# LSTM recurrence of a four-layer kernel: the 512 steps written out on three engines in place of 16 loop turns of 32 steps

## The chip, the core and the metric

The kernel runs on one core of one Trainium2 chip. The time is the device time in microseconds (us), from three runs of the kernel. PE is TensorE's matmul track, PEld its weight loads, DVE VectorE, ACT ScalarE, POOL GpSimd and SP SyncE. A q behind a name (PEldq, ACTq, DVEq) is that engine's sequencer, the part that reads the instructions and runs those that need no arithmetic unit: branches, register additions, separate semaphore waits.

## What is computed

Four layers, each a recurrence over time (the conditioning) and then a feed-forward part whose result is added to x. x has batch 8, 512 time steps and 256 features. The change concerns the recurrence of the last layer, an LSTM with 256 hidden units:

```python
xW = jnp.einsum('ntd,dg->ntg', x, Wx) + b
c0 = jnp.zeros_like(h0)

def step(carry, xw_t):
    prev_h, prev_c = carry
    A = xw_t + prev_h @ Wh
    i = jax.nn.sigmoid(A[:, 0:Hdim])
    f = jax.nn.sigmoid(A[:, Hdim:2 * Hdim])
    o = jax.nn.sigmoid(A[:, 2 * Hdim:3 * Hdim])
    g = jnp.tanh(A[:, 3 * Hdim:4 * Hdim])
    next_c = f * prev_c + i * g
    next_h = o * jnp.tanh(next_c)
    return ((next_h, next_c), next_h)
```

A step needs the state of the step before, so the 512 steps run one after another. The other layers are a plain tanh recurrence and a quantised feed-forward part (layer 0), a GRU with a mixture of experts (layer 1), a tanh recurrence with a mixture of experts (layer 2), and behind the LSTM a mixture of 16 experts that picks 64 tokens each.

## The kernel before, in words

`program` runs the stages one after another, with all engines meeting between two of them. `lstm_scan` (L240) is one stage. Everything is kept transposed: features on the 128 partitions, in two halves m = 0 and 1, and the 8 batch entries on the free axis.

The recurrent weight is split into two float16 parts, and so is the state: `hi` is the state rounded to float16 and `lo` the rest. A step on PE is 64 matmuls of 128 x 8 in `recur` (L315): 4 gates, 2 halves of the output, 2 halves of the state, 2 parts of the weight, hi and lo. They add into PSUM sums that already hold x @ Wx + b for the step. These sums are made for a block of 16 steps at a time, by `project` (L293), while the block before is worked through: 24 pieces per block (16 of x times the weight, in float32, which are two PE instructions each, and 8 of the bias), one or two at the end of each step (L343). `p` says which of two sets of PSUM banks is in use.

The order within a step is set by semaphores alone. PE waits for `hi` and `lo` of each half (L324 to L332) and tells ACT when the i, f and g sums of a half are whole, and then the o sums. ACT (L360 to L371) takes, for m = 0 and then m = 1, a sigmoid over i and f (L362) and a tanh over g (L364); then for each m the sigmoid of o (L368) and the tanh of the cell (L371), which waits for DVE. DVE (L394 to L414) makes, for each m, f times cell (L397), i times g (L399) and their sum, the cell (L402); then for each m the state as float16 into `hi` (L408), as float32 into a ring (L410), and the difference into `lo` (L413). Some of its waits (L396, L407, L412) are instructions of their own, since an arithmetic instruction carries one wait. After 16 steps DVE copies the ring's half into `cT`, the output of the stage (L415).

PE, ACT and DVE each run this as a loop of their own of 16 turns (`hinted_loop`, L94, a loop on one engine with a hint ahead of the branch back), each turn being 2 x 16 steps written out. So the wait values (q + 1, q + 2) and the columns of x and cT are computed in registers from the turn number i. The trace shows for this: one register addition per step on each engine (put down to L324, L370 and L411), an address computation four times a turn for L298 and twice for L415, and at the end of each turn an addition, a COMPARE_BRANCH and, at the head of the next, a BRANCH_PREFETCH_HINT and the recomputation of i (put down to L308 on PE, L355 on ACT, L389 on DVE). In the last turn PE projects a block beyond the last step, for which x has padding; nobody reads it.

Layer 0's and layer 2's recurrences are loops of the same kind. Layer 1's steps (L1315 and its neighbours on DVE) are written out over all 512 steps.

Of the kernel before, what the change touches and what calls it, by code (L numbers as in the profile page):

```python
# [93 lines left out]
def hinted_loop(nc, eng, n):  # L94

    return nc.Fori(0, n, engines=bass.OrderedEngineSet([eng.engine]), hint_back_edge=True)
# [143 lines left out]
def lstm_scan(nc, sem, xT, cT, ident, Wx, Wh, bias, h0):  # L240

    STEPS = 16
    COLS = STEPS * B
    PAIRS = T // (2 * STEPS)
# [3 lines left out]
    with ExitStack() as ctx:  # L248
# [26 lines left out]
        pieces = [(g, m, k) for g in range(4) for m in range(KC) for k in range(KC + 1)]  # L275
        block = ctx.enter_context(nc.Block())

        @block.sync
        def _(sp):
            sp.dma_start(brow[:], bias.unsqueeze(0).broadcast_to([THIRD * 3, 4 * D])).then_inc(b_loaded, 16)  # L280
            sp.dma_start(wx[:], chunks(Wx)).then_inc(loaded, 16)
            sp.dma_start(wh[:], chunks(Wh)).then_inc(loaded, 16)
            sp.dma_start(ring[:, 1, :, COLS - B:], chunks(h0)).then_inc(loaded, 16)

        @block.tensor
        def _(pe):
            def cols(g, m):
                return slice((GATES[g] * KC + m) * P, (GATES[g] * KC + m + 1) * P)

            def sums(p, g, m):  # L290
                return pre_o[p][m][:, 0, :] if g == O_ else pre_ifg[p][m][:, g, :]

            def project(p, base, piece):  # L293
                g, m, k = piece
                out = sums(p, g, m)
                first = k == 0 and g in (I_, O_)
                if k < KC:
                    nc.tensor.matmul(out, wx[:, k, cols(g, m)], xT[:, k, bass.ds(base, COLS)],  # L298
                                     start=first, stop=False, skip_group_check=True)
                else:  # L300
                    nc.tensor.matmul(out, b3[:, cols(g, m)], ones[:], start=first, stop=False,
                                     skip_group_check=True)

            pe.wait_ge(scaled, 1)
            for piece in pieces:
                project(0, 0, piece)
            pe.wait_ge(split, 1)
            with hinted_loop(nc, pe, PAIRS) as i:  # L308
                for p in range(2):
                    for s in range(STEPS):  # L310
                        at = s * B
                        q = i * (2 * STEPS) + (p * STEPS + s)
                        j = (s + 1) % 2

                        def recur(m, k, state, gates):  # L315

                            for g in gates:
                                for part in reversed(range(PARTS)):
                                    last = nc.tensor.matmul(sums(p, g, m)[:, at:at + B], wp[:, part, k, cols(g, m)],  # L319
                                                            state[j][:, k], start=False, stop=True,  # L320
                                                            skip_group_check=True)
                            return last

                        pe.wait_ge(hi_ready[0], q + 1)  # L324
                        recur(0, 0, hi, (I_, F_, G_))
                        recur(1, 0, hi, (I_, F_, G_))
                        pe.wait_ge(lo_ready[0], q + 1)
                        recur(0, 0, lo, (I_, F_, G_))
                        pe.wait_ge(hi_ready[1], q + 1)
                        recur(0, 1, hi, (I_, F_, G_))  # L330
                        recur(1, 0, lo, (I_, F_))
                        pe.wait_ge(lo_ready[1], q + 1)  # L332
                        recur(0, 1, lo, (I_, F_, G_)).then_inc(ifg_pre[0], 1)
                        recur(1, 0, lo, (G_,))
                        recur(1, 1, hi, (I_, F_, G_))
                        recur(1, 1, lo, (I_, F_, G_)).then_inc(ifg_pre[1], 1)
                        for m in range(KC):
                            for k in range(KC):
                                for state in (hi, lo):
                                    last = recur(m, k, state, (O_,))  # L340
                            last.then_inc(o_pre[m], 1)

                        for piece in pieces[s * len(pieces) // STEPS:(s + 1) * len(pieces) // STEPS]:  # L343
                            project(1 - p, i * (2 * COLS) + (p + 1) * COLS, piece)

        @block.gpsimd
        def _(pool):
# [2 lines left out]
        @block.scalar  # L350
        def _(act):
            act.preload_act_table(ACT.Sigmoid)
            act.wait_ge(scaled, 1)
            back = scale_register(nc, "l3_back", col[:, 3:4])
            with hinted_loop(nc, act, PAIRS) as i:  # L355
                for p in range(2):
                    for s in range(STEPS):
                        at = s * B
                        q = i * (2 * STEPS) + (p * STEPS + s)
                        for m in range(KC):  # L360
                            act.wait_ge(ifg_pre[m], q + 1)
                            nc.scalar.activation(s_if[m][:], pre_ifg[p][m][:, I_:F_ + 1, at:at + B], ACT.Sigmoid,  # L362
                                                 scale=back).then_inc(if_done[m], 1)
                            nc.scalar.activation(s_g[m][:], pre_ifg[p][m][:, G_, at:at + B], ACT.Tanh,  # L364
                                                 scale=back).then_inc(g_done[m], 1)
                        for m in range(KC):
                            act.wait_ge(o_pre[m], q + 1)
                            nc.scalar.activation(s_o[m][:], pre_o[p][m][:, 0, at:at + B], ACT.Sigmoid,  # L368
                                                 scale=back).then_inc(o_done[m], 1)
                            act.wait_ge(cell_ready[m], q + 2)  # L370
                            nc.scalar.activation(tc[m][:], cell[m][:], ACT.Tanh).then_inc(tc_done[m], 1)  # L371

        @block.vector
        def _(dve):
# [9 lines left out]
            for m in range(KC):  # L384
# [1 line left out]
                nc.vector.tensor_copy(hi[1][:, m], last).then_inc(hi_ready[m], 1)  # L386
                dve.wait_ge(hi_ready[m], 1)
                nc.vector.tensor_tensor(lo[1][:, m], last, hi[1][:, m], ALU.subtract).then_inc(lo_ready[m], 1)
            with hinted_loop(nc, dve, PAIRS) as i:  # L389
                for p in range(2):  # L390
                    for s in range(STEPS):
                        q = i * (2 * STEPS) + (p * STEPS + s)
                        j = s % 2
                        for m in range(KC):  # L394
                            dve.wait_ge(cell_ready[m], q + 1)
                            dve.wait_ge(if_done[m], q + 1)  # L396
                            nc.vector.tensor_tensor(fc[m][:], s_if[m][:, F_], cell[m][:], ALU.mult)  # L397
                            dve.wait_ge(g_done[m], q + 1)
                            nc.vector.tensor_tensor(ig[m][:], s_if[m][:, I_], s_g[m][:],  # L399
                                                    ALU.mult).then_inc(fresh_done[m], 1)  # L400
                            dve.wait_ge(fresh_done[m], q + 1)
                            nc.vector.tensor_tensor(cell[m][:], fc[m][:], ig[m][:],  # L402
                                                    ALU.add).then_inc(cell_ready[m], 1)
                        for m in range(KC):
                            this = ring[:, p, m, s * B:(s + 1) * B]
                            dve.wait_ge(o_done[m], q + 1)
                            dve.wait_ge(tc_done[m], q + 1)  # L407
                            nc.vector.tensor_tensor(hi[j][:, m], s_o[m][:], tc[m][:], ALU.mult  # L408
                                                    ).then_inc(hi_ready[m], 1)
                            nc.vector.tensor_tensor(this, s_o[m][:], tc[m][:], ALU.mult).then_inc(h_ready[m], 1)  # L410
                            dve.wait_ge(hi_ready[m], q + 2)  # L411
                            dve.wait_ge(h_ready[m], q + 1)  # L412
                            nc.vector.tensor_tensor(lo[j][:, m], this, hi[j][:, m], ALU.subtract  # L413
                                                    ).then_inc(lo_ready[m], 1)  # L414
                    nc.vector.tensor_copy(cT[:, :, bass.ds(i * (2 * COLS) + p * COLS, COLS)], ring[:, p, :, :])  # L415
# [2045 lines left out]
```

## Time and profile before

| | us |
|---|---|
| median of 3 runs | 5717.36 |
| lowest, highest | 5716.53, 5729.44 |
| the profiled execution's own time | 5721.61 |
| its span in the profile | 5719.9 |
| LSTM stage, first recurrent matmul to the last copy | 3954.2 to 5270.5 |
| PE busy in the whole span | 4727.6 (83%) |
| DVE busy | 2503.7 (44%) |
| ACT busy | 1576.7 (28%) |

The mean granted clock of PE over the span is 0.742, where 1 is 2.4 GHz and 0.5 is 1.2 GHz. The profile is of one execution. Times in it are microseconds from the start of the span, if ns isn't said. In a timeline's row the second number is the length and the bracket at its end the idle time of that engine before it, with what ended it; "issue" there is time in which the engine waited for nothing that the profile shows. Instructions of the sequencers aren't counted as busy.

### The profile page before, as it was taken

The numbers are of one execution on the slowest core, as the hardware profiler recorded it, in microseconds if no ns is written. First come the engines' busy times: TensorE is split into PE (matmuls) and PEld (weight loads), VectorE is DVE, ScalarE is ACT, GpSimd is POOL, SyncE is SP. The second block draws the span as 40 slices with busy tenths as digits, with TensorE's granted clock in tenths as the row PEclk, the third lists the DMA queues.
The fourth block names the chain that finished last, engine by engine and source line by source line (L and its number), as shares of the span: only waits on it lengthen the run. The fifth ranks groups of instructions, "written<-read, shape, count | busy, mean of one in ns | idle before, by whom it ended". The sixth has DMA issues, their size and how long they took to land. (4 is left out here: it accounts for less than half of the span.)

```text
span 5719.9 us, 207392 instructions
## 1 busy us (share of the span) xinstructions
PE 4727.6 (83%) x84926; PEld 3971.0 (69%) x84934; DVE 2503.7 (44%) x13908; ACT 1576.7 (28%) x9151; POOL 609.6 (11%) x593
## 2 busy tenths in 40 slices
PE   6775568999999998699998269965999999998566
PEld 5774147888888887588886246644888888887233
DVE  1114854455555553244444222225555555555211
ACT  2221222333333332122221011101444444443111
POOL 0000000111111112100010310013000000000144
PEclk6555665899999999699999579985555555555788
DMA  0000010344334445300000122222000000000243
GB/s 35 3 2 17 0 47 3 119 139 137 126 132 147 138 139 180 128 2 2 2 2 10 52 69 65 65 59 86 4 4 4 4 4 4 4 4 4 72 88 75
DMA packets 140979, 311.43 MB, mean 54 GB/s; under 512 B 17508, under 2 KB 109956, under 8 KB 124506
## 3 DMA queue, kind: packets, MB, share of 16 engines
q0 software_dynamic: 41856, 188.63, 10.6%
q1 hardware_dynamic: 93128, 104.96, 5.9%
q8 instruction: 681, 11.16, 0.8%
q10 hardware_dynamic: 5138, 5.25, 0.3%
q14 instruction: 176, 1.44, 0.1%
HBM read 238.61 MB, written 63.71 MB: 53 GB/s over the span
## 5 line engine op out<-in xcount | busy, mean ns | idle before, releaser
L319 PE MATMUL l_ifg<-l_hi,l_wp 128*128 128x8 f16 x12288 | 559.5, 169 | 38.8 <-issue 32.5
L319 PE MATMUL l_ifg<-l_lo,l_wp 128*128 128x8 f16 x12288 | 566.8, 169 | 3.3 <-DVE l_lo L413 3.3
L319 PEld LDWEIGHTS l_ifg<-l_hi,l_wp 128*128 128x128 f16 x12288 | 450.8, 105 | 142.2 <-DVE l_hi L408 104.0
L319 PEld LDWEIGHTS l_ifg<-l_lo,l_wp 128*128 128x128 f16 x12288 | 460.7, 105 | 4.7 <-DVE l_lo L413 4.7
L362 ACT ACTIVATE l_s_if<-l_ifg 128x16 f32<-128x16 f32 x1024 | 189.4, 185 | 698.2 <-PE l_ifg L319 636.1
L1017 PE MATMUL l_ps_h<-l_rowsT,l_wbuf 128*128 128x128 f32 x1920 | 343.3, 298 | 23.3 <-issue 15.6
L397 DVE TENSOR_TENSOR l_fc<-l_s_if,l_cell 128x8 f32<-128x8 f32 x1024 | 172.0, 168 | 395.7 <-ACT l_s_if L362 395.7
L298 PE MATMUL l_ifg<-x_T,l_wx 128*128 (+1 forms) x792 | 302.2, 487 | 21.9 <-DVE l_wx L382 21.9
L1027 PE MATMUL l_ps_y<-l_wbuf,l_hid 128*128 128x256 f32 x960 | 299.4, 408 | 8.0 <-DVE l_y L1233 8.0
L1017 PEld LDWEIGHTS l_ps_h<-l_rowsT,l_wbuf 128*128 128x128 f32 x1920 | 271.3, 196 | 34.4 <-issue 19.7
L118 PE MATMUL l_pre<-l_hi,l_wp 128*128 128x8 f16 x4096 | 196.2, 171 | 105.8 <-ACT l_hi L211 105.8
L1611 DVE TENSOR_TENSOR l_lo<-l_ring,l_hi 128x16 f16<-128x16 f32 x512 | 111.8, 218 | 378.8 <-ACT l_ring L1555 373.6
L118 PEld LDWEIGHTS l_pre<-l_hi,l_wp 128*128 128x128 f16 x4096 | 165.0, 107 | 144.9 <-ACT l_hi L211 138.3
L234 DVE TENSOR_TENSOR l_lo<-l_ring,l_hi 128x16 f16<-128x16 f32 x512 | 89.8, 175 | 397.8 <-ACT l_ring L212 397.8
L319 PE MATMUL l_o<-l_hi,l_wp 128*128 128x8 f16 x4096 | 263.3, 168 | 0.0
L319 PE MATMUL l_o<-l_lo,l_wp 128*128 128x8 f16 x4096 | 263.3, 168 | 0.0
L1315 DVE TENSOR_TENSOR l_rh_hi<-l_r,l_ring 128x16 f16<-128x16 f32 x512 | 90.0, 176 | 370.0 <-ACT l_r L1133 365.5
L1554 ACT ACTIVATE l_hi<-l_ps_pre 128x16 f16<-128x16 f32 x512 | 94.3, 184 | 535.3 <-PE l_ps_pre L118 535.3
L1101 ACT ACTIVATE l_hid<-l_ps_h,l_wbuf 128x128 f32<-128x128 f32 x480 | 176.5, 368 | 205.9 <-PE l_ps_h L1017 181.4
L371 ACT ACTIVATE l_tc<-l_cell 128x8 f32<-128x8 f32 x1024 | 214.3, 209 | 62.0 <-DVE l_cell L402 12.7
L319 PEld LDWEIGHTS l_o<-l_hi,l_wp 128*128 128x128 f16 x4096 | 230.7, 104 | 0.0
L319 PEld LDWEIGHTS l_o<-l_lo,l_wp 128*128 128x128 f16 x4096 | 230.7, 104 | 0.0
(400 smaller groups left out, 11203.2 us busy)
## 6 DMA issues: line engine op xcount, KB each, us to landing
l2e_w<-in_L_ffn_W_dram SPq DMA_DIRECT2D x21, 1024.0 KB, 13.5
l_rows<-l_expert_in SPq DMA_DIRECT2D x120, 128.0 KB
l_expert_out<-l_y SPq DMA_DIRECT2D x120, 128.0 KB
l3e_w<-in_L_ffn_w_dram SPq DMA_DIRECT2D x48, 256.0 KB, 3.5
expert_in<-l2r_zeros SPq DMA_DIRECT2D x1, 5124.0 KB
l2e_rows<-expert_in SPq DMA_DIRECT2D x7, 732.0 KB
expert_out<-l2e_y ACTq DMA_DIRECT2D x7, 732.0 KB
x_T<-in_xT_dram SPq DMA_DIRECT2D x1, 4096.0 KB, 13.4
```

The source lines that it names most:

```text
L118: last = nc.tensor.matmul(out, w[:, part, k, cols], state[:, k], start=False, stop=True, skip_group_check=True)
L298: nc.tensor.matmul(out, wx[:, k, cols(g, m)], xT[:, k, bass.ds(base, COLS)], start=first, stop=False, skip_group_check=True)
L319: last = nc.tensor.matmul(sums(p, g, m)[:, at:at + B], wp[:, part, k, cols(g, m)], state[j][:, k], start=False, stop=True, skip_group_chec ...
L362: nc.scalar.activation(s_if[m][:], pre_ifg[p][m][:, I_:F_ + 1, at:at + B], ACT.Sigmoid, scale=back).then_inc(if_done[m], 1)
L371: nc.scalar.activation(tc[m][:], cell[m][:], ACT.Tanh).then_inc(tc_done[m], 1)
L397: nc.vector.tensor_tensor(fc[m][:], s_if[m][:, F_], cell[m][:], ALU.mult)
L1017: last = nc.tensor.matmul(h_ps[c % 2][:, 0:P], wbuf[m % 3][:, k * H + c * P:k * H + (c + 1) * P], rowsT[:, m % 2, k, :], start=(k == 0), s ...
L1027: last = nc.tensor.matmul(y_ps[:], hid[:, m % 2, c, :], wbuf[m % 3][:, AT_W2 + c * D:AT_W2 + (c + 1) * D], start=(c == 0), stop=(c == HC - 1))
L1101: nc.scalar.activation(hid[:, m % 2, c, :], h_ps[c % 2][:, 0:P], ACT.Relu, bias=wbuf[m % 3][:, AT_B1 + c:AT_B1 + c + 1]).then_inc(hid_read ...
L1315: nc.vector.tensor_tensor(rh_hi, r[:], prev, ALU.mult).then_inc(rh_hi_ready, 1)
L1554: nc.scalar.activation(hi[:], src, ACT.Tanh, scale=back).then_inc(hi_ready, 1)
L1611: nc.vector.tensor_tensor(lo[:], ring[:, p, :, at:at + B], hi[:], ALU.subtract).then_inc(lo_ready, 1)
```

## The change

The loops of `lstm_scan` on PE, ACT and DVE become Python loops: the program holds all 512 steps of each engine one after another. All wait values and addresses are then constants. The projection of a block beyond the last step is left out. `hinted_loop` stays in use for layers 0 and 2.

```diff
@@ PE
             pe.wait_ge(split, 1)
-            with hinted_loop(nc, pe, PAIRS) as i:
+            for i in range(PAIRS):
                 for p in range(2):
                     for s in range(STEPS):
...
-                        for piece in pieces[s * len(pieces) // STEPS:(s + 1) * len(pieces) // STEPS]:
-                            project(1 - p, i * (2 * COLS) + (p + 1) * COLS, piece)
+                        if i * 2 + p + 1 < 2 * PAIRS:
+                            for piece in pieces[s * len(pieces) // STEPS:(s + 1) * len(pieces) // STEPS]:
+                                project(1 - p, i * (2 * COLS) + (p + 1) * COLS, piece)
@@ ACT
             back = scale_register(nc, "l3_back", col[:, 3:4])
-            with hinted_loop(nc, act, PAIRS) as i:
+            for i in range(PAIRS):
@@ DVE
-            with hinted_loop(nc, dve, PAIRS) as i:
+            for i in range(PAIRS):
                 for p in range(2):
                     for s in range(STEPS):
                         q = i * (2 * STEPS) + (p * STEPS + s)
```

## Rows read from the trace of the kernel before

**Rows 1.** Waits of 3954 to 5269 us: engine, line waited for: us, times, longest.

```profile
PEld l_ifg L319 <- DVE l_hi L408: 104.0, 496, 0.5
PEld l_ifg L319 <- issue: 38.0, 15, 3.0
```

**Rows 2.** Windows, stretch between two back edges: busy us (count), then granted clock, DMA share, GB/s.

```profile
4118.80:4198.50 79.70, 79.11 (x2126) 72.90 (x2127) 46.87 (x379) 35.73 (x255) 0.00 (x0) 0.50 0.02 4
```

**Rows 3.** Timeline at the third back edge: start us, length us, engine, line [idle before].

```profile
4198.63 0.17 DVE L408 TENSOR_TENSOR l_hi<-l_s_o,l_tc 128x8 f16<-128x8 f32 x1
...
4201.12 0.40 PEld L319 LDWEIGHTS l_ifg<-l_hi,l_wp 128*128 128x128 f16 x12 [2.44 <-issue]
...
4203.53 0.15 PEld L319 LDWEIGHTS l_ifg<-l_hi,l_wp 128*128 128x128 f16 x3 [0.20 <-DVE l_hi L408]
```

**Rows 4.** Sequencer instructions by line (q behind the engine): ns min/median/max.

```profile
L308 PEldq COMPARE_BRANCH  x16: 88/3033/3493, 4033.2 to 5268.5; - x16
...
L355 ACTq COMPARE_BRANCH  x16: 44/49/68, 4034.0 to 5269.4; - x16
...
L389 DVEq COMPARE_BRANCH  x16: 61/64/85, 4034.9 to 5270.3; - x16
...
L370 ACTq ALU_OP  x512: 35/35/46, 3955.8 to 5268.8; - x171
```

**Rows 5.** Timeline of ACT in the first turn.

```profile
3983.44 0.21 ACT L371 ACTIVATE l_tc<-l_cell 128x8 f32<-128x8 f32 x1
3983.55 0.16 ACT L368 ACTIVATE l_s_o<-l_o 128x8 f32<-128x8 f32 x1
...
3985.14 0.19 ACT L362 ACTIVATE l_s_if<-l_ifg 128x16 f32<-128x16 f32 x1 [1.12 <-PE l_ifg L319]
...
3985.91 0.21 ACT L371 ACTIVATE l_tc<-l_cell 128x8 f32<-128x8 f32 x1
3986.19 0.18 ACT L368 ACTIVATE l_s_o<-l_o 128x8 f32<-128x8 f32 x1
...
3987.61 0.19 ACT L362 ACTIVATE l_s_if<-l_ifg 128x16 f32<-128x16 f32 x1 [1.12 <-PE l_ifg L319]
```

**Rows 6.** Timeline of ACT in the fifth turn, first sigmoid of eight steps.

```profile
4299.56 0.19 ACT L362 ACTIVATE l_s_if<-l_ifg 128x16 f32<-128x16 f32 x1 [1.12 <-PE l_ifg L319]
...
4302.30 0.19 ACT L362 ACTIVATE l_s_if<-l_ifg 128x16 f32<-128x16 f32 x1 [1.06 <-PE l_ifg L319]
...
4317.10 0.19 ACT L362 ACTIVATE l_s_if<-l_ifg 128x16 f32<-128x16 f32 x1 [1.12 <-PE l_ifg L319]
...
4319.94 0.19 ACT L362 ACTIVATE l_s_if<-l_ifg 128x16 f32<-128x16 f32 x1 [1.13 <-PE l_ifg L319]
...
4332.27 0.19 ACT L362 ACTIVATE l_s_if<-l_ifg 128x16 f32<-128x16 f32 x1 [1.12 <-PE l_ifg L319]
...
4335.09 0.19 ACT L362 ACTIVATE l_s_if<-l_ifg 128x16 f32<-128x16 f32 x1 [1.47 <-PE l_ifg L319]
...
4349.89 0.19 ACT L362 ACTIVATE l_s_if<-l_ifg 128x16 f32<-128x16 f32 x1 [1.12 <-PE l_ifg L319]
...
4352.47 0.19 ACT L362 ACTIVATE l_s_if<-l_ifg 128x16 f32<-128x16 f32 x1 [1.24 <-PE l_ifg L319]
```

**Rows 7.** DMA queues of code: 77 us of the first turn, then of the fifth.

```profile
q14 instruction: 5, 0.04, 0.2%
...
q8 instruction: 17, 0.28, 1.5%
q14 instruction: 4, 0.03, 0.1%
```

**Rows 8.** Timeline of DVE in layer 1, whose steps are written out.

```profile
1969.35 0.17 DVE L1315 TENSOR_TENSOR l_rh_hi<-l_r,l_ring 128x16 f16<-128x16 f32 x1 [0.41 <-ACT l_r L1133]
1969.74 0.18 DVE L1316 TENSOR_TENSOR l_rh<-l_r,l_ring 128x16 f32<-128x16 f32 x1 [0.22 <-issue]
```

**Rows 9.** Timeline of the end of the stretch.

```profile
5270.18 0.29 DVE L415 COPY c_T<-l_ring 128x256 f32 x1
```

## The prediction

> **What bounds the kernel now.** I read the waits of the LSTM stretch first, then its windows with the granted clock, then the timeline of one back edge, then what the sequencers ran there.
>
> The stretch (3954 to 5270 us) is a serial chain of 512 steps: PE forms the gate sums, ACT the sigmoids and tanh, DVE the cell and the new state, and PE can't start the next step before the state is there. In the waits [rows 1] PE's weight loads waited for DVE's new state 496 times, 104.0 us in all, 0.21 us each: the ordinary turn-round of a step. They waited 15 times, 38.0 us in all, for "issue", which is nothing that the profile shows: 2.53 us each. 15 is the number of back edges that 16 loop turns have. Between two of them PE has a matmul in work for 79.1 of 79.7 us, at the lower clock, 1.2 GHz (granted 0.50) [rows 2]. The timeline of one back edge [rows 3] shows what is late: DVE starts the new state at 4198.63, and an ordinary step's first weight load would stand 0.2 us behind; here it stands at 4201.12, 2.44 us after the last one. The sequencer rows give the reason: PE's COMPARE_BRANCH takes 3033 ns in the median (up to 3493), DVE's 64 and ACT's 49 [rows 4]. It begins while the array still works off what is queued, so that some 2.3 of its 3.0 us show. DVE and ACT are back at their first wait long before.
>
> **The change, part by part.**
>
> *The 15 taken branches go.* Excess of a back edge over an ordinary turn-round: 38.0/15 - 0.21 = 2.32 us, times 15 = 34.9 us, all on the chain, since nothing else runs in this stretch. What is late next is DVE's new state, as in every other step; that is the 0.21 left in. Against it: the step after a back edge runs 2.41 us (4201.12 to 4203.53 [rows 3]), because its inputs are all waiting, where an ordinary one takes 2.47 (five of them lie between ACT's first sigmoids at 4319.94 and 4332.27 [rows 6]). That gift goes too: 15 x 0.06 = 0.9 us.
>
> *Register instructions.* Each engine adds once a step to a register for a wait (L324, L370, L411). ACT's takes 35 ns [rows 4] and stands between L368 and L371 of the first half; L371 waits for DVE's cell anyway. DVE's runs while L408 executes and L410 isn't later for it. PE's sequencer is ahead of the array. Address arithmetic for L298 and L415 likewise. Gain 0, at most one 35 ns a step (18 us) if every cover failed to be one; I take 0. At the end DVE loses one addition and one untaken branch behind its last copy [rows 9]: 0.1 us gained.
>
> *The last projection.* The 24 pieces of turn 16's second half computed a block that nobody reads. They stand after the gate sums of their step, in PE's time before the next state; steps with one piece and with two are equally long (2.47), so removing them shortens no step. The stage ends with DVE's copy at 5270.18 [rows 9], after PE's last matmul. Gain 0.
>
> *Instruction fetch on DVE.* This is the part that a count of branches misses. In each turn four steps are longer: ACT's first sigmoids are 2.74, 2.84, 2.82 and 2.58 us apart in steps 6, 13, 20 and 26 [rows 6], so 0.27, 0.37, 0.35 and 0.11 over 2.47, 1.10 us a turn, 17.6 us over 16. They are 7, 7 and 6 steps apart; DVE has 19 instructions a step (12 of arithmetic, 6 waits of their own, 1 addition), and in the trace the stalls stand 128 instructions apart; four packets of 8 KB a turn on the queue for such code [rows 7] fit that. So DVE stops some 0.3 us at each edge between blocks of 128. Written out, DVE has 512 x 18 + 32 = 9248 instructions, 72 edges. Two per step more or less, they drift over all places of a step; by my count 67 fall where the chain runs and 5 in the pause after the last L413. Now it is 64 (the fifth of a turn is hidden by the back edge). At the mean of 0.275: 67 x 0.275 = 18.4, 0.8 us more than now. Bounds 0.11 and 0.37 per edge: 7.4 and 24.8 us, so 10.2 less or 7.2 more than now.
>
> Here a rule speaks against the trace: the Trainium skill's page "Runtime: NRT & Kernel Launch", section "Instruction fetch mechanics", has it that prefetch is sequential and crossing a block is mostly hidden. By that rule the 17.6 us would vanish too, with a time of about 5666. The trace does not bear it out: the stalls stand in the middle of straight runs, and layer 1, whose steps are already written out, has them (rival 2).
>
> *Instruction fetch on ACT.* ACT's turn (32 x 9 and a few) is not fetched again: in a later turn the queue brought 4 packets, DVE's own, in the first 5 [rows 7]. Written out, ACT has 4096 instructions, 32 new edges. The single one of the first turn lies in step 12 between L371 of the first half (3985.91) and L368 of the second (3986.19): 0.28 apart where 0.11 is usual (3983.44, 3983.55), and the step is still 2.47 long (3985.14 to 3987.61) [rows 5]. Its place is 118 instructions behind the load of the scale register (3 of the loop's head, 12 steps of 9, 7 more). Without the head and the additions that is 14 steps of 8 and 6 more, which is the same gap; and 128 is 16 x 8, so all later edges fall in it too. I take 0. If my count is off by one, each edge stands before L371 and costs up to DVE's dearest 0.37: 11.8 us.
>
> *Instruction fetch on PE.* PE's turn of some 4300 instructions is fetched anew in every turn already, 17 packets of 16 KB [rows 7], and steps without a DVE stall are all 2.47. Written out it is the same stream. 0.
>
> **Sum:** 34.9 - 0.9 + 0.1 - 0.8 = 33.3 us. The profiled execution took 5721.6 us, so 5688.3 on its own scale; it lies 4.2 above the median of the three runs (5717.4), so 5684 for the median.
>
> **The rivals.**
>
> 1. *The branch is not what costs.* The Trainium skill's page "Advanced Engine Details and Errata", section "Control Flow Timing", gives a compare-and-branch some 108 ns; by it 15 of them are 1.6 us and the time stays at about 5716. DVE's and ACT's branches are even shorter, 64 and 49 ns; PE's is 3033 [rows 4]. For the rival to hold, PE's 2.3 us must come from something else that stays, and the timeline shows nothing else late: DVE's new state was there. 3%.
> 2. *Straight code hides DVE's fetches.* Gain 33.3 + 18.4 = 51.7: 5666. Against: in layer 1's written-out steps L1315 at 1969.35 and L1316 at 1969.74 are 0.39 apart, 0.22 of it idle for nothing but issue, though the inputs of both are there; one of the two like it that I found [rows 8]. 4%.
> 3. *The fetches eat the gain.* DVE's edges at the dear end and ACT's on the chain: 33.3 - 6.4 - 11.8 = 15.1 us, 5702. For: 128 being a multiple of 8 puts all of ACT's edges in one place, so an error of one instruction in my count costs all of it. Against: both need to go wrong at once. 7%.
> 4. *Slower: PE's own block edges show.* PE crosses about 268 edges of 256 instructions in the stage (512 steps of some 134). If they began to cost when the blocks are no longer those of a loop, the point of decision is 33.3/268 = 0.12 us each; at 0.3 us, what a DVE edge costs, 80 us would be lost and the time would be 5764. Against: the loop's turn is fetched block by block today and none of its edges shows. 3%.
> 5. *The clock rises.* Without the pauses PE might get 2.4 GHz. If a fifth of a step's 2.47 us were saved by it, an estimate, 512 steps would give 253 us, 5464. But 79.7 us on end without a pause are granted 0.50 now [rows 2]. 1%.
>
> My forecast has 82%, 20 to 45 us of gain.
>
> **How the numbers follow.** Predicted 5684 us. Low end: DVE's edges at 0.11 each, 33.3 + 11.0 = 44.3, 5673; high end: rival 3, 5702. A measurement of this kernel tells 0.3%, 17 us, from no change. Faster by more: forecast, rivals 2 and 5, 0.87; within it: rivals 1 and 3, 0.10; slower: 0.03.
>
> **What would show it.** In the profile after: no COMPARE_BRANCH of PE in the stretch; the 15 waits of PE for "issue" gone; ACT's 0.11 between L371 and L368 grown to 0.28 once in 16 steps with the step still 2.47; on DVE a step longer by 0.1 to 0.37 each seventh; twice as many packets, 32 more at least, on the queue of DVE's and ACT's code; DVE's last copy near 5237. Wrong if a pause of PE stays at every 32nd step (rival 1), if no step is long (2), if each sixteenth step grows on ACT's account (3), if steps grow every second or so (4), or if the granted clock reads 1.0 (5).

## The result, and the profile after

The changed kernel takes 5673.81 us in the median of four runs (5667.97 to 5679.11), the kernel before 5716.94 beside it: 43 us less; the ratio is 0.9921 [0.9902, 0.9939], the brackets being its 95% interval. The forecast was 5684, with 5673 as its low end. Timed again later, the same kernel gave 0.9932 [0.9919, 0.9946], 5680.7 against 5723.31. By the two ratios the change is worth 39 to 45 us, where 33.3 were forecast.

After the change all numbers of lines behind L343 are one higher (the first sigmoid L362 is L363, `hi` L408 is L409, the copy L415 is L416). The waits of the LSTM stretch after, with the same columns as [rows 1]:

```profile
PEld l_ifg L319 <- DVE l_hi L409: 108.0, 518, 0.6
...
DVE l_hi L409 <- issue: 3.0, 10, 0.3
DVE l_ig L400 <- issue: 2.0, 9, 0.2
DVE l_ring L411 <- issue: 2.0, 9, 0.2
DVE l_fc L398 <- issue: 1.1, 4, 0.3
```

The row `PEld l_ifg L319 <- issue` of before, 38.0 us in 15 waits, has no successor. PE waits for DVE's new state in every step, 0.21 us each, and the 32 waits of DVE for "issue" show what else breaks a step now. The windows of the whole stretch and of 79 us of it:

```profile
3944.20:5219.00 1274.80, 1259.20 (x33985) 1161.24 (x33983) 763.96 (x6163) 573.87 (x4088) 0.00 (x0) 0.50 0.02 4
4024.00:4103.00 79.00, 78.72 (x2125) 72.60 (x2123) 47.37 (x384) 35.67 (x255) 0.00 (x0) 0.50 0.02 4
```

The clock is granted at 0.50, 1.2 GHz, without the pauses as with them [rows 2]. The copy that ends the stretch, from the view of its line:

```profile
L416 DVE COPY c_T<-l_ring x32: 284/286/289, 3984.8 to 5221.0; 128x256 f32<-128x256 f32 x32
```

From the first recurrent weight load (3944.2) to that last copy are 1276.8 us where before had 1316.0 (3954.2 to 5270.2 [rows 1, 9]): the stage is 39 us shorter. I took it apart by the distances of ACT's first sigmoids, as in [rows 6]: the median step, what the steps over a back edge have above it, and what all other steps have above it.

| profiled execution | stage, us | median step | over back edges | other steps |
|---|---|---|---|---|
| before | 1316.0 | 2.467 | 34.6 (15) | 17.7 |
| after | 1276.9 | 2.460 | 0 | 16.8 |
| after, second time | 1277.5 | 2.460 | 0 | 17.4 |

So 34.6 of the 39 us are the back edges. The rest is better read from means than from these medians. An ordinary step takes 2.453, 2.460 or 2.467 us, and how many take which differs between executions of the same code: 399 of the 426 ordinary steps are at 2.466 or 2.467 in before's profile, 218 of 425 in the profile of its repeat below. The mean of an ordinary step is 2.466 and 2.463 us in these two, and 2.459 to 2.461 in four profiles of the changed code. Against the means the back edges cost 34.6 and 35.4 us, the long steps of DVE 18.1 and 18.8 us before and 17.0 in all four after, and the ordinary steps together are 1.3 to 3.5 us shorter. Outside this stage the first execution after was 15 us shorter than the one before (spans of 5666.0 and 5719.9, less the stages), and the second 3 us. No code is changed there.

One of DVE's stalls is seen in its timeline, here in the seventh step:

```profile
3961.18 0.16 DVE L411 TENSOR_TENSOR l_ring<-l_s_o,l_tc 128x8 f32<-128x8 f32 x1
3961.44 0.17 DVE L414 TENSOR_TENSOR l_lo<-l_ring,l_hi 128x8 f16<-128x8 f32 x1
3961.54 0.17 DVE L409 TENSOR_TENSOR l_hi<-l_s_o,l_tc 128x8 f16<-128x8 f32 x1
3961.95 0.17 DVE L411 TENSOR_TENSOR l_ring<-l_s_o,l_tc 128x8 f32<-128x8 f32 x1 [0.24 <-issue]
```

L411 needs nothing that L409 didn't already have and starts 0.41 us behind it, where the step before it has 0.08 to 0.09 between the two. Such a gap shows at 67 places of DVE's stream, at multiples of 128 instructions from one another, in 67 of the 72 block edges: the count of the prediction. They cost 17.0/67 = 0.25 us each, where it had 0.275. The stall is not a packet that comes late: on this queue DVE's packet begins 1.06 us (median of 72) behind the last instruction ahead of an edge, and has landed some 16 us before the next edge. What DVE's sequencer does at the edge stays open.

### The profile page after: what moved, and what is told of

The parts are those of the page before. It is cut to its first block and busy times, and to the rows that moved or that the text cites. A ratio compares the mean times of both kernels' runs of the same rounds, so it can differ in the third digit from the quotient of the medians.

```text
span 5666.0 us, 205510 instructions
## 1 busy us (share of the span) xinstructions
PE 4719.1 (83%) x84894; PEld 3966.1 (70%) x84894; DVE 2499.4 (44%) x13908; ACT 1573.0 (28%) x9151; POOL 610.0 (11%) x593
## 5 line engine op out<-in xcount | busy, mean ns | idle before, releaser
L319 PE MATMUL l_ifg<-l_lo,l_wp 128*128 128x8 f16 x12288 | 568.2, 169 | 3.3 <-DVE l_lo L414 3.3
L319 PE MATMUL l_ifg<-l_hi,l_wp 128*128 128x8 f16 x12288 | 560.7, 169 | 12.3 <-DVE l_hi L409 10.2
L319 PEld LDWEIGHTS l_ifg<-l_hi,l_wp 128*128 128x128 f16 x12288 | 452.0, 105 | 108.0 <-DVE l_hi L409 108.0
L319 PEld LDWEIGHTS l_ifg<-l_lo,l_wp 128*128 128x128 f16 x12288 | 462.2, 105 | 5.5 <-DVE l_lo L414 4.7
L363 ACT ACTIVATE l_s_if<-l_ifg 128x16 f32<-128x16 f32 x1024 | 187.5, 183 | 664.8 <-PE l_ifg L319 602.7
L398 DVE TENSOR_TENSOR l_fc<-l_s_if,l_cell 128x8 f32<-128x8 f32 x1024 | 170.9, 167 | 357.3 <-ACT l_s_if L363 355.8
L298 PE MATMUL l_ifg<-x_T,l_wx 128*128 128x128 f32 x768 | 293.0, 487 | 22.3 <-DVE l_wx L383 22.3
L1018 PEld LDWEIGHTS l_ps_h<-l_rowsT,l_wbuf 128*128 128x128 f32 x1920 | 271.6, 197 | 35.4 <-issue 20.9
L319 PE MATMUL l_o<-l_hi,l_wp 128*128 128x8 f16 x4096 | 263.4, 168 | 0.0
L319 PE MATMUL l_o<-l_lo,l_wp 128*128 128x8 f16 x4096 | 263.4, 168 | 0.0
L319 PEld LDWEIGHTS l_o<-l_hi,l_wp 128*128 128x128 f16 x4096 | 230.8, 104 | 0.0
L319 PEld LDWEIGHTS l_o<-l_lo,l_wp 128*128 128x128 f16 x4096 | 230.7, 104 | 0.0
L372 ACT ACTIVATE l_tc<-l_cell 128x8 f32<-128x8 f32 x1024 | 213.5, 209 | 58.2 <-DVE l_cell L403 7.9
```

Of the source, the lines that this page charges most:

```text
L1018: last = nc.tensor.matmul(h_ps[c % 2][:, 0:P], wbuf[m % 3][:, k * H + c * P:k * H + (c + 1) * P], rowsT[:, m % 2, k, :], start=(k == 0), s ...
```

## The experiments

All times are beside the kernel before on the same chip. Where a kernel ran once, no interval is given.

**Which engine's loop matters.** Two kernels split the change. In one only PE's loop is written out, in the other only ACT's and DVE's:

```diff
-            with hinted_loop(nc, pe, PAIRS) as i:
+            for i in range(PAIRS):
```

> Only PE's 16 turns are written out, ACT and DVE keep their loops. Theory (the 15 taken branches of PE are what costs): PE's waits for issue, 38.0 us before, are gone, the stage from its first recurrent matmul to DVE's last copy is 33 to 36 us shorter than before's 1316, and the whole kernel takes 5681 to 5684 us. Rival (all three engines' back edges, DVE's copy and refetch among them, hold up the chain together): less than half of it, 5700 or more, since DVE still turns back 15 times.

> Only ACT's and DVE's turns are written out, PE keeps its loop. Theory: the 15 pauses of 2.3 us stay; the steps between are 3 to 7 ns shorter as far as the 7 ns seen between the two profiles come from ACT's and DVE's waits (at most 3.6 us); the kernel takes 5713 to 5717 us. Rival (three engines together): 10 us or more are gained here, 5707 or less.

PE alone: 5691.3 us, 0.9944 [0.9928, 0.9961], stage 1280.7. ACT and DVE alone: 5716.17 us, 0.999 [0.998, 1.0], stage 1313.3. Its waits still hold PE's 15 pauses:

```profile
PEld l_ifg L319 <- DVE l_hi L408: 98.5, 503, 0.6
PEld l_ifg L319 <- issue: 40.0, 15, 3.1
```

So the gain is PE's loop. Writing out DVE's and ACT's adds 3 us to it (1280.7 to 1277.5), which the other steps' excess accounts for: 20.5 with DVE looped and PE not, 17.4 with both written out. Looped, DVE has a block edge at the head of each turn, which PE's pause covers in the kernel before; without the pause the first step of a turn shows it (2.69, 2.62 and 2.58 us in the first three that have one).

The median ordinary step in this second kernel is 2.460 us, as after the change, though PE's loop stands. In six of the profiled executions it is 2.466 or 2.467 (the kernel before and its repeat, the two shifts of PE's code by 128, both shifts of ACT's), in all others but one (turns of 16 steps) 2.460. Kernels with and without PE's loop stand on both sides, so the shorter step does not come from the branches being gone. Both profiles of before are on the one side and all four of the changed code on the other; whether that is chance or the place of the code stays open.

**Fewer edges, and an edge without its hint.** One kernel has 8 turns of 64 steps in place of 16 of 32, on all three engines; the other drops the hint ahead of PE's branch back.

```diff
-            with hinted_loop(nc, pe, PAIRS) as i:
-                for p in range(2):
+            with hinted_loop(nc, pe, PAIRS // 2) as i2:
+                for ii, p in ((0, 0), (0, 1), (1, 0), (1, 1)):
+                    i = i2 * 2 + ii
```

```diff
-            with hinted_loop(nc, pe, PAIRS) as i:
+            with nc.Fori(0, PAIRS, engines=bass.OrderedEngineSet([pe.engine])) as i:
```

> 8 turns of 64 steps in place of 16 of 32, on all three engines: 7 back edges in place of 15, PE's turn twice as long (some 8600 instructions). Theory (a fixed cost for each taken branch of a long PE turn): 8 x 2.27 = 18 us gained, 5699; PE's COMPARE_BRANCH still takes some 3.0 us. Rival (the cost grows with the length of the turn): the branch takes 4 to 6 us and little is gained, 5710 or more.

> The kernel before with PE's loop of the LSTM without the hint ahead of its branch. In before's trace PE's branches back took 0.34 us in layer 0 (turn of 2187 instructions) and 0.36 us in layer 2 (2696), with the hint, and 3.03 us in the LSTM (4295). Theory (the hint doesn't reach its branch in a turn this long, so the branch waits for its target's code): no change, COMPARE_BRANCH still 3.0 us, 5717. Rival (the hint works, and 3 us is what is left of something longer): the branch takes 4 us or more and the kernel 5730 or more.

64-step turns: 5688.86 us, 0.9943 [0.9927, 0.996], stage 1281.5. Not half of the edges' cost was gone, as the theory had it, but all of it: no step over an edge is longer than its neighbours. Without the hint: 5746.45 us, 1.0046 [1.003, 1.0063], stage 1333.5. PE's branch in the two, from the view of its line, the first of the 64-step turns and the second without the hint:

```profile
L308 PEldq COMPARE_BRANCH  x8: 87/443/459, 4113.6 to 5234.5; - x8
```

```profile
L308 PEldq COMPARE_BRANCH  x16: 83/4745/5045, 4039.6 to 5292.6; - x16
```

The same instruction takes 443, 3033 [rows 4] or 4745 ns, so its own duration isn't the cost; it waits for something, and the queue of PE's code shows for what. In before one packet begins some 3.9 us ahead of each branch, and one behind its start, by 0.4 to 1.2 us. At the edge of [rows 3] the branch runs from 4197.9 to 4200.9, and from 4194.00 to 4201.90 that queue has this one packet, from 4198.4 to 4199.4:

```profile
q8 instruction: 1, 0.02, 0.7%
```

The branch ends 1.35 to 1.51 us behind the end of the packet at all 15 edges, and 1.35 to 1.52 us behind it at all 116 edges of the eight profiles that keep PE's loop and its hint, the 64-step turns with their free edges left aside. Without the hint one packet still begins some 3.9 us ahead, but at 10 of the 15 edges two begin behind the branch's start (0.5 to 0.9 and 1.0 to 1.6 us) and it takes 4.6 to 5.0 us; at the other five there is one (0.95 to 1.1 us) and it takes 3.35 to 3.75. So the hint spares most edges one packet. It is worth (53.6 - 34.6)/15 = 1.3 us an edge.

**Where the code lies.** If it is code that is late, the place of the loop in its blocks should matter and the work in the turn should not. Semaphore increments that nobody waits for, ahead of PE's loop, shift it:

```diff
+            for _ in range(128):
+                pe.nop().then_inc(pad, 1)
             pe.wait_ge(scaled, 1)
```

> The kernel before, loops kept, with 128 increments of an unused semaphore on PE at the start of the stage, where PE waits for weights: head and branch of its loop lie half a block later. Theory (the place of head and branch against the blocks decides): PE's branch takes less than 1 us in place of 3.0, 30 us or more are gained, 5685 to 5693. Rival (the cost belongs to the turn's length of 17 blocks, wherever it lies): 3.0 us, no change.

> As the run with 128, with 64 increments: a quarter of a block later. Theory (place decides): either 3.0 us or below 1 us, and with the 128 and the unshifted one it says which part of a block is the bad one. Rival (length decides): 3.0 us.

Shifted by 128: 5723.06 us, 1.0003 [0.9993, 1.0012], stage 1317.0. The branch fell to 1064 ns, and yet the edges cost 37.3 us. Shifted by 64: 5717.07 us in a single run, stage 1325.4, branch 2478 ns, 26.0 us over the edges and another 20.5 in the steps behind them. Both totals, 37.3 and 46.5, are above before's 34.6; for the shift by 128 the theory had 30 us or more gained. The timeline of PE's weight loads behind an edge in the shift by 64:

```profile
4187.65 0.50 PEld L299 LDWEIGHTS l_o<-x_T,l_wx 128*128 128x128 f32 x2
4188.03 0.15 PEld L302 LDWEIGHTS l_o<-l_ones,l_b 96*128 96x128 bf16 x1
4189.92 0.40 PEld L322 LDWEIGHTS l_ifg<-l_hi,l_wp 128*128 128x128 f16 x12 [1.74 <-issue]
```

Here 1.74 us at the branch are seen; its waits show a second pause per edge, in the o gate of the turn's first step:

```profile
PEld l_ifg L322 <- issue: 29.3, 15, 2.3
...
PEld l_o L322 <- issue: 21.5, 15, 1.7
```

The stall isn't bound to the branch. A part of it moves into the turn: it stands in front of the 27th weight load of the turn with the shift by 128 (the 28th or 29th at 3 of the 15 edges), and in front of the 59th with the shift by 64. 32 pairs of a load and a matmul are 64 instructions, the difference of the shifts. So the second pause is at a fixed place of the code. It too ends 1.2 to 1.6 us behind the end of a packet of PE's code, at all 30 edges of the two kernels, so I read it as an edge between blocks; and the branch's own duration says little of what a back edge costs.

**Turn length, once more.** Four turns of 128 steps, turns of 64 shifted by 128 instructions, and turns of 16 steps:

```diff
-            with hinted_loop(nc, pe, PAIRS // 2) as i2:
-                for ii, p in ((0, 0), (0, 1), (1, 0), (1, 1)):
-                    i = i2 * 2 + ii
+            with hinted_loop(nc, pe, PAIRS // 4) as i4:
+                for ii, p in [(a, b) for a in range(4) for b in range(2)]:
+                    i = i4 * 4 + ii
```

```diff
-    STEPS = 16
+    STEPS = 8
```

> The kernel before with four loop turns of 128 steps on the three engines. If the cheap branch of the 64-step turns came from the turn's length: again no long step at a back edge, PE's branch well below 1 us, stage near 1281 us, ratio 0.994. If it came from where that turn's code happened to lie: 3 back edges of up to 2.3 us may be there, 7 us, ratio 0.995; the time can't tell the two, the step at the edge and the branch's duration can.

> The 64-step turns with 128 semaphore increments on PE ahead of the loop, half a block of its code. If the free back edge is a matter of where the code lies: some of the 7 edges show 1 to 2.4 us in the branch or in the steps next to it, stage 5 to 17 us longer than the 1281.5 us without the shift. If it is a matter of the turn's length: 7 edges without a long step, stage within 2 us of 1281.5.

> The kernel before, its three loops with turns of 16 steps (blocks of 8) in place of 32: 31 back edges in place of 15. If a back edge of PE costs some 2.3 us whatever the turn's length (theory): 16 more edges, 37 us longer, ratio 1.006. If the cost comes from where a turn's target and its branch lie among the blocks of code, which a run before suggests (turns of 64 steps: PE's branch 443 ns in the median, no long step): the cost of an edge may be anything from 0 to 4.7 us, and the ratio anything from 0.994 to 1.02. The work of a turn is the same per step, but the copies and projections are cut finer.

128 steps: 5692.91 us, 0.9943 [0.9926, 0.9959], stage 1286.0, branch 2215 ns; the three steps over an edge take 3.97, 3.91 and 3.94 us, 1.5 more than an ordinary one. Turns of 64, shifted: 5717.93 us, 0.9989 [0.9979, 0.9999], stage 1310.0, branch 2354 ns; the seven steps over an edge take 6.07 to 6.70 us, 4.0 more than ordinary. Its weight loads over one edge:

```profile
4284.18 0.15 PEld L302 LDWEIGHTS l_o<-l_ones,l_b 96*128 96x128 bf16 x1
4286.07 0.40 PEld L323 LDWEIGHTS l_ifg<-l_hi,l_wp 128*128 128x128 f16 x12 [1.74 <-issue]
...
4286.72 0.13 PEld L323 LDWEIGHTS l_ifg<-l_lo,l_wp 128*128 128x128 f16 x2
4288.86 0.34 PEld L323 LDWEIGHTS l_ifg<-l_lo,l_wp 128*128 128x128 f16 x10 [2.01 <-issue]
```

Two stalls, one at the branch and one a few matmuls into the turn, for the same loop that had none unshifted. That settles it: a back edge of PE costs 0 to 4.0 us by where the code lies, 2.3 us in the kernel before, and the number of steps in the turn is not what decides.

Turns of 16 steps: 5866.67 us, 1.0249 [1.0231, 1.0266], stage 1460.5. Its 31 edges cost 80.5 us, 2.6 each, where the theory had 2.3. The rest missed what I expected. An ordinary step is 2.693 us, 0.227 more than before's mean, 116 us in all: the 24 projection pieces are now spread over 8 steps, three a step in place of 1.5, and a piece costs as much on half the columns (its weight load has a median of 333 ns in both). PE is busy without a gap, and has no wait for DVE left:

```profile
4005.00:4040.00 35.00, 35.00 (x899) 35.00 (x899) 19.48 (x157) 14.64 (x105) 0.00 (x0) 0.50 0.01 3
```

PE is the bound of that kernel. DVE's stalls vanish in it too, on DVE itself: of its waits for "issue" one of 0.3 us is left. Its turn of 16 steps isn't fetched again: from 3965 to 5220 us the queue of DVE's and ACT's code brings 77 packets in before and one here.

```profile
q14 instruction: 77, 0.63, 0.2%
```

```profile
q14 instruction: 1, 0.01, 0.0%
```

**DVE's stalls.** If they are block edges, they can be put where DVE waits anyway. Increments ahead of a step fill up to the edge, so that each lies in the pause before L398:

```diff
+                        if to_edge < 18:
+                            for _ in range(to_edge):
+                                dve.nop().then_inc(pad, 1)
+                            to_edge = 128
+                        to_edge -= 18
```

> The changed kernel with padding on DVE that does get into the program: increments of an unused semaphore, 128 of them, behind the last L413 of a step, some two for each block, so that every block edge falls into DVE's pause. (Empty instructions without an increment, as in the two runs before, left no instruction in the program.) Theory (the 67 longer steps are edges of blocks of 128 DVE instructions): the steps of 2.55 to 2.83 us are gone but for a few at the start, and the stage is 14 to 17 us shorter than the changed kernel's 1277, 1260 to 1263; the kernel at 0.990 of before. Rival (something else makes those steps long): they stay, 1277 and 0.993.

5660.79 us, 0.9897 [0.9881, 0.9914], stage 1261.7: 15.8 us less than the changed kernel's second profile. One step of 3.47 us is left, where the first edge needs 15 increments at once; all others are ordinary. The fetches stay, 105 packets in the stage, and are hidden. This kernel beats both, and its interval doesn't touch that of the change timed again.

**ACT's edges.** Increments ahead of ACT's steps move its edges by 3 and by 6 instructions:

```diff
             back = scale_register(nc, "l3_back", col[:, 3:4])
+            for _ in range(3):
+                act.nop().then_inc(pad, 1)
```

> The changed kernel with three increments of an unused semaphore on ACT ahead of its first step. Theory (an edge costs where it falls in the step): each of ACT's 32 edges falls between L368 and L371 of the first half, one step in 16 is 0.2 to 0.35 us longer on ACT's account, the stage 7 to 11 us longer than 1277. Rival (ACT's edges are hidden wherever they fall): 1277.

> The changed kernel with 6 semaphore increments on ACT ahead of its steps, so that its block edges fall 6 instructions earlier in a step. If an edge in the dense part costs what one of DVE costs: 32 steps are 0.1 to 0.37 us longer, 3 to 12 us in the stage, and ACT shows a gap once in 16 steps. If ACT's edges are hidden wherever they fall: stage 1277 to 1278 us, no gap on ACT.

5683.33 us in a single run, stage 1279.3, for 3; 5680.55 us, 0.9923 [0.9906, 0.994], stage 1279.5, for 6. Both executions have the longer ordinary step (2.464 and 2.465 in the mean), which is the 2 us. The excess of the other steps is 16.1 and 15.8 us, all of it at DVE's places. In the changed kernel the timeline of ACT at one of its edges, and the code packet that comes with it (it begins between 4056.60 and 4056.75), are:

```profile
4055.67 0.21 ACT L372 ACTIVATE l_tc<-l_cell 128x8 f32<-128x8 f32 x1
4055.79 0.16 ACT L369 ACTIVATE l_s_o<-l_o 128x8 f32<-128x8 f32 x1
4056.05 0.21 ACT L372 ACTIVATE l_tc<-l_cell 128x8 f32<-128x8 f32 x1
4057.37 0.18 ACT L363 ACTIVATE l_s_if<-l_ifg 128x16 f32<-128x16 f32 x1 [1.12 <-PE l_ifg L319]
```

```profile
q14 instruction: 1, 0.01, 18.2%
```

The packet begins 0.6 us behind the second L372, in ACT's pause. The shift by 3 brings it to 0.24 us behind it, that by 6 to 0.11 behind the L369 ahead of it. But a packet isn't its edge: on DVE it begins 1.06 us behind the last instruction ahead of the edge, and at ACT's one visible gap [rows 5] 0.9 us (it begins at 3986.8). So the edges themselves lie 0.9 to 1.1 us earlier, an estimate: around the first L372, around the second L363, and around the first L363 of a step, where its pause ends. In none of the three did ACT show a gap: ACT's edges cost nothing at three places of a step.

**Repeats.** Four runs were of kernels already known. One is the change, timed again. Three were meant as shifts, but a `nop()` that signals no semaphore leaves no instruction in the program, so that they say only how well a result repeats.

> The changed kernel once more, timed beside the others. Between the first two profiles only 39 us of the 54 lay in the LSTM stage, and layer 1 alone differs by 11 us among the profiles so far. Theory (all of the gain is the stage's 39 us less the 3 to 4 that a quicker step gave that one profile): the ratio is 0.9935 to 0.9945, about 33 us. Rival (the long code changes the other stages too): 0.9920 again, with layer 1 at 1566 or less.

> The changed kernel with empty instructions on DVE behind the last L413 of a step (some two for each block), so that each of its block edges falls into DVE's pause. Theory (the 67 longer steps are block edges of 128 DVE instructions): the steps of 2.55 to 2.83 us are gone, all but a few stand at 2.46, and the stage is 15 to 17 us shorter than the changed kernel's 1277, so 1260 to 1262; the kernel some 0.3% faster than the changed one. Rival (the long steps come from the fetch traffic or something else that counts instructions of another engine): they stay, 1277.

> The changed kernel with three empty instructions on ACT ahead of its first step. In the changed kernel's trace ACT's own fetches come once in 16 steps, each 0.6 us after the second half's L371, in ACT's pause. Theory (an edge between blocks costs where it falls in the step): moved three instructions up, each of the 32 edges falls between L368 and L371 of the first half, where the chain runs, that L371 starts 0.25 to 0.35 us late once in 16 steps, and the stage is 7 to 11 us longer than the changed kernel's 1277. Rival (ACT's fetches are hidden wherever they fall): no such steps and 1277.

> The kernel before, loops kept, with 128 empty instructions on PE at the start of the stage, where PE waits for weights anyway: its loop's head and branch both lie half a block of 256 later. Turns of 64 steps showed a branch of 0.44 us, so it isn't the length alone. Theory (what counts is where head and branch lie against the blocks): the branch changes, to below 1 us, and with it 30 us or more are gained, as much as by writing the loop out: 5685 to 5693. Rival (the cost belongs to a turn of 17 blocks, wherever it lies): the branch still takes 3.0 us, no change.

The change: 0.9932 and 0.9933, both [0.9919, 0.9946], and 5682.87 in a single run, with stages of 1277.5, 1277.6 and 1277.5. The kernel before: 1.0005 [0.9996, 1.0015], stage 1316.0. The ratio, 0.9932, is just below the 0.9935 to 0.9945 expected. The stage repeats to 0.7 us within a kernel, the remainder of the program to some 15 us: 4403.9 and 4418.0 us for before, 4389.1, 4400.8, 4402.7 and 4403.5 for after.

## Why the prediction was right or wrong

The mechanism was right: the pause at PE's back edge bounds each 32nd step, and goes with the branch. The gain was put too low: 33.3 us, with 44.3 as the most that the range allowed (5673). The first ratio puts the time at 5672 (0.9921 x 5716.94 = 5671.8), 1 us outside; the later one puts it at 5678, inside. What failed is the sum, the last of the steps below.

- *The 15 taken branches:* 34.9 - 0.9 = 34.0 forecast, 34.6 measured (35.4 in the repeat), all of it by writing out PE alone. The reason was missing. I took the 3.0 us for what a taken branch of PE costs; it is a wait for code, and by where the code lies the loss is 0 to 4.0 us an edge. This term held because it took the price from this very loop. The Trainium skill's page "Runtime: NRT & Kernel Launch", section "Instruction fetch mechanics", says that a taken branch whose target is outside the fetched window has to have it brought first; the traces agree, with branches that end 1.35 to 1.52 us behind the end of a code packet.
- *Register instructions, last projection:* 0 forecast. The stage, its edges taken off, is no shorter by them: the ordinary step is 2.461 us in the mean in the kernel without the hint, with all three engines' additions, as in the change.
- *DVE's fetches:* the count of 67 visible edges was exact. The mean was the mis-sized term: 0.275, from the four places of a turn, against 0.25 over all places of a step. So instead of 0.8 us lost, 1.0 to 1.8 were gained. (The third long step of the fifth turn is step 19 and not 20, so they are 7, 6 and 7 steps apart; no sum hangs on it.)
- *ACT's fetches:* 0 forecast, 0 measured, but not as told. I expected L371 to L368 to grow from 0.11 to 0.28 once in 16 steps, as in [rows 5]; it stays 0.12, and the one gap of before's first turn has no successor. The rise by 32 packets on that queue was wrong as well: 80 became 104. A turn fetched 5 of DVE's blocks and not 4, since my window of the fifth turn was cut at 77 us; 104 is the 72 and 32 counted.
- *PE's fetches:* 0 forecast and found; with no branch, no step shows a stall of PE in the 265 blocks fetched. With a branch it can show two.
- *The sum* is the step that failed, in its last line: I carried the stage's difference over as if all else stood still. The stage became 39 us shorter, not 33.3: 0.6 to 1.4 more on the edges, 1.8 to 2.6 on DVE's fetches, and 1.3 to 3.5 on the ordinary step, for which the sum had no term. The stages outside had none either; they were 15 us shorter in the first execution and 3 in the second, and they differ by 14 us between executions of one kernel. What makes both vary stays open. The low end of the range, 5673, held DVE's bound alone, though the runs of before shown spread over 13 us.

Of the rivals: the branch did matter (1), the straight code still has its DVE stalls (2), they ate nothing (3), PE's own edges don't show (4), and the clock stays at 0.50 (5). For rival 1 the Trainium skill's page "Advanced Engine Details and Errata", section "Control Flow Timing", has about 108 ns for a compare-and-branch; the last branch of each loop, which isn't taken, takes 83 to 88 ns here, and the others 443 to 4745 ns in the median by what they wait for.

## What to carry to other kernels

A loop on a serial chain whose body is larger than what an engine keeps of its code can stall at every back edge, and the stall is a matter of place (turns of 32, 64 and 128 steps on PE were fetched anew; ACT's turn of 32 and DVE's of 16 weren't, and showed no stall): look for waits on "issue" at and just behind each branch, and price it from that loop, not from another. Longer turns can do nearly as well as no loop (64 steps: 0.9943 against 0.9932, with an eighth of the code), but check each layout, since a shift of 128 instructions took that gain away. What the straight code then shows is the block edges of the engines on the chain; they fall in every 128th instruction of DVE and can be moved into a pause by a few idle instructions.

## What the runs showed of the hardware

- PE's COMPARE_BRANCH took 443, 1064, 2215, 2354, 2478, 3033, 3533 and 4745 ns in the median of eight layouts of one loop, and the time lost per edge followed it poorly: 2.5 us at 1064 ns, 2.3 at 3033. Where it waited, it ended 1.35 to 1.52 us behind the end of a packet on the queue of PE's code (116 edges of eight profiles).
- The hint ahead of the branch was worth 1.3 us an edge (3.6 without, 2.3 with).
- A block of DVE's code is 128 instructions in 8 KB here (104 packets, 0.85 MB for DVE and ACT, in the stage after), and its edge costs 0.25 us in straight code, though the block has landed some 16 us earlier; PE's edges of 16 KB (265 packets, 4.34 MB) cost nothing there. From the views of the DMA queues of the stage, before and then after:

```profile
q8 instruction: 287, 4.70, 1.4%
q14 instruction: 80, 0.66, 0.2%
```

```profile
q8 instruction: 265, 4.34, 1.4%
q14 instruction: 104, 0.85, 0.2%
```

- An idle instruction that increments a semaphore takes DVE some 93 ns: fifteen in a row stand 92 to 93 ns apart. They made one step 1.0 us longer, since part of them ran in DVE's pause.
